# A recommendation kernel: out1 steps, look-ups and compares in other periods, VectorE's side operations ahead of a product

### What does this kernel compute?

```python
e = stack([tbl_f[ids[:, f]] for f in range(39)], axis=1)         # 2048 x 39 x 16
x = e
outs = []
for W in (W0, W1):                                                # 128 x 39*39, 128 x 128*39
    inter = (x[:, :, None, :] * e[:, None, :, :]).reshape(B, last * 39, 16)
    x = einsum('bid,hi->bhd', inter, W)
    outs.append(x.sum(axis=-1))
z = concatenate(outs, axis=-1)                                    # out0, out1
h = relu(concatenate([z, dense_ctx], axis=1) @ W_top1 + b_top1)
h = relu(h @ W_top2 + b_top2)
y = h @ W_top3
```

### What does the change do?

The out1 steps of a tile begin one period earlier and are cut into other portions. The eight compares of a tile stand in three periods rather than two, and the look-up, its reduce, and the transfers tied to it move from period 2 (and 6) to 3 (and 7). On VectorE the order within a chunk was low half, product, other operations; it becomes low half, other operations, product. The low square of chunk 4 moves behind that chunk's low half.

```diff
-COMPARE_AT = {(0, 0): 0, (0, 1): 1, (0, 3): 2, (0, 4): 3, (1, 0): 4, (1, 1): 5, (1, 3): 6, (1, 4): 7}
-
-OUT1 = {(6, 0): (0, 0, 6), (6, 1): (0, 6, 13), (7, 0): (0, 13, 19), (7, 1): (0, 19, 26), (8, 0): (0, 26, 32), (8, 1): (0, 32, F),
-        (9, 0): (1, 0, 6), (9, 1): (1, 6, 13), (10, 0): (1, 13, 19), (10, 1): (1, 19, 26), (11, 0): (1, 26, 32), (11, 1): (1, 32, F)}
+COMPARE_AT = {(0, 2): 0, (0, 3): 1, (0, 5): 2, (1, 0): 3, (1, 4): 4, (2, 0): 5, (2, 2): 6, (2, 4): 7}
+LOOK_AT = 3
+
+OUT1 = {(5, 1): (0, 0, 15), (6, 1): (0, 15, 18), (7, 0): (0, 18, 20), (7, 1): (0, 20, 22), (8, 0): (0, 22, 30), (8, 1): (0, 30, F),
+        (9, 0): (1, 0, 7), (9, 1): (1, 7, 15), (10, 0): (1, 15, 22), (10, 1): (1, 22, 30), (11, 0): (1, 30, 35), (11, 1): (1, 35, F)}
...
-                there, t = ahead(it, p, 2)
-                if there and (not isinstance(it, int) or it * PAIR + t + 1 < TILES):
-                    load_idb(it, t + 1, 0)
-                there, t = ahead(it, p, 3)
+                there, t = ahead(it, p, LOOK_AT)
                 if there:
+                    if not isinstance(it, int) or it * PAIR + t + 1 < TILES:
+                        load_idb(it, t + 1, 0)
                     put_fields(it, t)
...
-            def make(it, k, c, more):
-
-                low(it, k, c)
-                if c + 2 < CH:
-                    multiply(it, k, c + 2)
+            def follow(it, k, c, more):
+
+                if c + RING < CH:
+                    multiply(it, k, c + RING)
                 elif more:
-                    multiply(it, k + 1, c + 2 - CH)
+                    multiply(it, k + 1, c + RING - CH)
...
                 for c in range(CH):
                     if more:
+                        low(it, k, c)
                         if c == 4:
                             square_low(it, k)
-                        make(it, k, c, after)
                     for (at, place), chunk in COMPARE_AT.items():
...
-                    look, t = ahead(it, p, 2)
+                    look, t = ahead(it, p, LOOK_AT)
                     if look and c == 3:
                         keep_looked(it, t, 0)
...
+                    if more:
+                        follow(it, k, c, after)
...
-                look, t = ahead(it, p, 2)
+                look, t = ahead(it, p, LOOK_AT)
                 if look:
                     look_up(it, t, 0)
```

More of the change, by code:

```diff
@@ L637, in _ @@
             multiply(0, 0, 1)
-            def make(it, k, c, more):
-                low(it, k, c)
-                if c + 2 < CH:
-                    multiply(it, k, c + 2)
+            def follow(it, k, c, more):
+                if c + RING < CH:
+                    multiply(it, k, c + RING)
                 elif more:
-                    multiply(it, k + 1, c + 2 - CH)
+                    multiply(it, k + 1, c + RING - CH)
             for c in range(CH):
+                low(0, 0, c)
                 if c == 4:
                     square_low(0, 0)
-                make(0, 0, c, True)
+                follow(0, 0, c, True)
             def period(it, p):
```

### Where does the old version spend its time?

How to read it: one execution, slowest core, us unless ns; L and a number is a source line. 1 busy time by engine, 2 the same in 40 slices (tenths; PEclk the granted TensorE clock), 3 DMA queues, 4 the chain that set the end, 5 groups by cost and what they waited for, 6 DMA issues and landing times.

```text
span 803.5 us, 16758 instructions
## 1 busy us (share of the span) xinstructions
PE 691.7 (86%) x5568; PEld 586.9 (73%) x5568; DVE 638.0 (79%) x1061; ACT 540.7 (67%) x1163; POOL 516.4 (64%) x488
## 2 busy tenths in 40 slices
PE   1305856999899998999899998999899999999897
PEld 1304645888788886888688887888688878888786
DVE  4619779798978999698978899798978897888800
ACT  3014756776867787577867786777767786788742
POOL 6777777777777777777777777777777781000000
PEclk9999978999999999999999999999999999999999
DMA  7289979577859787596959696687949695864000
GB/s 179 47 135 242 168 206 134 127 136 175 131 135 161 161 157 161 117 146 140 141 126 152 148 169 150 144 146 154 146 115 156 136 154 118 156 142 132 1 5 1
DMA packets 209048, 109.46 MB, mean 136 GB/s; under 512 B 175596, under 2 KB 185001, under 8 KB 208886
## 3 DMA queue, kind: packets, MB, share of 16 engines
q1 hardware_dynamic: 193170, 104.52, 62.8%
q0 software_dynamic: 15488, 4.00, 7.3%
q10 hardware_dynamic: 356, 0.52, 0.3%
HBM read 99.00 MB, written 9.97 MB: 136 GB/s over the span
## 4 chain that ended last, share of the span: by engine, by line
PE 49%; POOL 15%; DVE 14%; issue 11%; ACT 5%; DMA 3%; SPq 1%; DVEq 0%; ACTq 0%; POOLq 0%
POOL emb L418 15%; PE acc L786 11%; DVE lo L607 7%; PE px L739 7%; PE px L740 6%; PE mid L767 6%; PE px L741 6%; PE acc L803 3%; DVE onehot L575 3%; PE acc L814 3%; ACT hi L432 2%; DVE ring L602 2%; PE mid L749 2%; PE px L734 2%; PE mid L754 1%
## 5 line engine op out<-in xcount | busy, mean ns | idle before, releaser
L418 POOL DMA_INDIRECT emb<-in_tbl,idx x484 | 516.2, 1067 | 150.2 <-issue 146.1
L432 ACT ACTIVATE hi<-ring 128x512 fp32r<-128x512 f32 x384 | 232.0, 605 | 144.7 <-DVE ring L602 79.7
L607 DVE TENSOR_TENSOR lo<-ring,hi 128x512 fp32r<-128x512 f32 x384 | 262.4, 683 | 64.1 <-ACT hi L432 63.2
L602 DVE TENSOR_TENSOR ring<-ops 128x512 f32<-128x512 f32 x384 | 269.2, 701 | 43.8 <-DMA ops<-eT 25.9
L739 PE MATMUL px<-hi,w0h 128*128 128x512 f32 x384 | 164.2, 428 | 2.3 <-DVE lo L607 2.3
L786 PE MATMUL acc<-gram,w1T 128*128 128x128 f32 x1248 | 158.4, 278 | 0.0
L786 PEld LDWEIGHTS acc<-gram,w1T 128*128 128x128 f32 x1248 | 149.5, 191 | 11.2 <-issue 7.7
L740 PE MATMUL px<-hi,w0l 128*128 128x512 f32 x384 | 157.0, 409 | 0.0
L741 PE MATMUL px<-lo,w0h 128*128 128x512 f32 x384 | 155.4, 405 | 0.0
L432 ACT ACTIVATE gram<-mid 128x960 f32<-128x960 f32 (+1 forms) x128 | 83.4, 711 | 43.0 <-PE mid L767 43.0
L767 PE MATMUL mid<-diag,xT 64*128 64x160 f32 x1024 | 88.1, 311 | 26.2 <-ACT diag L505 20.7
(11 more groups left out here) (67 smaller groups left out, 604.8 us busy)
## 6 DMA issues: line engine op xcount, KB each, us to landing
ops<-eT SPq DMA_DIRECT2D x465, 156.0 KB
emb<-in_tbl,idx POOLq DMA_INDIRECT x484, 5.8
ops<-eT SPq DMA_DIRECT2D x155, 44.0 KB
eT<-emb SPq DMA_DIRECT2D x14, 312.0 KB
eT<-emb SPq DMA_DIRECT2D x14, 296.0 KB
idb<-in_idsT SPq DMA_DIRECT2D x16, 256.0 KB
w1T<-in_W1T SPq DMA_DIRECT2D x1, 2496.0 KB
ops<-eT SPq DMA_DIRECT2D x24, 78.0 KB
```

The lines of the kernel that those rows point to most:

```text
L418: pool.indirect_dma_start(out=emb[:, n, f, :], out_offset=None, in_=tables[f], in_offset=bass.IndirectOffsetOnAxis(ap=idx[:, n, f:f + 1], ...
L432: return act.activation(dst, src, ACT.Copy)
L602: dve.tensor_tensor(ring[c % RING][:, :], ops[:, b, n, columns(k)], ops[:, b, m, columns(k)], ALU.mult).then_inc(product, 1)
L607: dve.tensor_tensor(lo[:, c, :], ring[c % RING][:, :], hi[:, c, :].bitcast(F32), ALU.subtract).then_inc(lo_ready, 1)
```

### How long did it take before?

| | before |
|---|---|
| median of 3 runs | 804.41 us (802.98 to 805.16) |
| the profiled execution | 805.3 us, span 803.5 us, granted TensorE clock 0.972 |
| TensorE busy | 691.7 us, 86% |
| VectorE busy | 638.0 us, 79% |
| ScalarE busy | 540.7 us, 67% |
| GpSimd busy | 516.4 us, 64% |
| VectorE in low halves, products, compares | 262.4, 269.2, 66.4 us |

### What was expected?

It took TensorE as close to the bound, busy 85.14 of 89.00 us a pass. Savings of 1.5 + 0.7 - 0.4 = 1.8 us plus half of 1.65 us of clock made 2.6; seven passes, 18 us, less 1 us tail: 787 us, range 773 to 799.

### What happened to the run time?

The kernel now needs 3.6% more time.

The changed kernel takes 832.72 us (831.41 to 835.1) against 804.65 us before: slower by a factor of 1.0356, 95% interval 1.0328 to 1.0384. The forecast was 787 us. The profiled execution spans 830.8 us, at a mean granted clock of 0.963 (0.972 before).

A forecast was written before the change was run, and what follows sets the result against it.

The forecast's parts named there:

- the change adds no work: Whole kernel: the change only moves work, 15 of a tile's 39 out1 steps (about 3.8 us) going into period 5.
- one cost in its sum: Period 5: TensorE's wait for diag grows about 0.4 us, as the first compare now precedes the product ScalarE needs.
- The gain that was forecast: Seven steady passes: 2.6 us saved in each, 18 us in all, against 1 us more in the tail; 787 us.
- The 1.48 us wait behind period 5: TensorE's wait for VectorE's low square at the first product after period 5; it should vanish, counted as 1.5 us a pass.
- the sum had 1.8: Steady pass before any clock gain: 1.5 + 0.7 - 0.4 = 1.8 us saved, from low square, emb and diag waits.
- the clock, of which the sum counted half: Period 5, granted clock averaging 0.85: up to 1.65 us a pass (0.15 of 11 us) to gain, half counted.
- The term for the waits for emb: Look-ups: the reduce comes 0.7 us earlier, so most emb waits, 5.4 us in seven places, go; 0.7 us a pass.
- The rival that was named: Operations ahead of products delay ScalarE's high halves 0.2 us in each of 64 periods, nothing recovered: 817 us; slower, chance 0.07.

### Why was the prediction wrong?

The forecast was 787 us, 773 to 799, and faster with a chance of 0.87; measured were 832.7 us, after 804.7.

**The main cause is the moved broadcast of the ids.** The change moves the look-up from period 2 to 3 and takes the broadcast of the next tile's ids along, in SyncE's queue behind the twenty loads of ops (the operands of the products) of that period. Before, the ids left at 360.55 for compares at 381.94. Now SyncE first waits for the period's transposes, takes 7.97 us to issue the loads, and sends the ids at 348.69 for a compare whose turn came at 352.8; it ran at 356.95. VectorE waited for ids 57.9 us in 13 places (3.3 us before), TensorE's wait for VectorE's low square grew from 46.4 to 75.5 us, and six passes of eight periods took 93.3 us each on average instead of 88.8. With the broadcast alone put back to period 2 the changed kernel took 801.8 us, 31 us less. The kernel before, with this move alone, took 901.7 us. The step of the prediction that failed is that the change adds no work: it priced work, and had no term for a transfer that changes its place in a queue, though the diff shows the move.

**The second cause is the new order on VectorE, through GpSimd.** The prediction gave the order one cost in its sum: 0.4 us a pass, because the copy diag, which the correlation reads, would come later. With the broadcast put back, the new order took 801.8 us and the old one 782.9 us: 18.9 us. Diag was a small part of it: TensorE's wait for it in period 5 was 1.84 us with the new order and 1.65 us with the old. What grew were GpSimd's gathers, the indirect DMAs for the embeddings, which need no result of the low half or the product. The new order puts low square, compare and product in one run without a low half between them, and gathers that began under the low square of this run took about 2.0 us; the mean of a gather rose to 1.122 us against 1.008 us with the old order. A pass has 62, with 0.30 us between two: 88.2 us, for a pass that takes 84.7 us with the old order. GpSimd then sets the pace: 67% of the chain that ended last is gathers, against 15% before. It reaches TensorE through SyncE, which waited 95.4 us for gathers (0.2 us with the old order) before it could write their rows out and go on to the loads behind; ScalarE waited 19.1 us for one of these loads, that of the dense inputs, against 3.1 us. With the broadcast in period 2 and only the low square back ahead of the low half, the mean was 1.028 us and the kernel took 785.9 us. So the place of the low square is shown to cost 15.9 us; that it does so by way of the gathers is read from these waits. The prediction left GpSimd out. Its busy share of 64% looks like room, but the 0.30 us of issue between gathers are not in that share, and with them the gathers took 1.367 us each and 84.8 us of a pass of 88.7 already before.

The Trainium skill, page "SBUF — State Buffer", section "Who interferes with whom", says that a VectorE instruction with two SBUF inputs contends with a GpSimd instruction that reads SBUF, since its second input comes through a shared read interface. By that rule of the Trainium skill the product and the low square, which have both inputs in SBUF, hold up a gather, which reads its indices from SBUF, and the low half, which has one input in PSUM, does not. The trace agrees. With the broadcast in period 2 and the old order, these gathers (start, us) and VectorE instructions ran side by side:

```profile
292.44 0.94 POOL L419 DMA_INDIRECT emb<-in_tbl,idx  x1 [0.30 <-issue]
293.69 1.13 POOL L419 DMA_INDIRECT emb<-in_tbl,idx  x1 [0.30 <-issue]
295.13 1.02 POOL L419 DMA_INDIRECT emb<-in_tbl,idx  x1 [0.30 <-issue]
```

```profile
292.20 0.68 DVE L608 TENSOR_TENSOR lo<-ring,hi 128x512 fp32r<-128x512 f32 x1
292.92 0.70 DVE L603 TENSOR_TENSOR ring<-ops 128x512 f32<-128x512 f32 x1
293.52 0.48 DVE L576 TENSOR_SCALAR onehot<-idb,c 125x1024 bf16<-125x1024 f16 x1
293.92 0.68 DVE L608 TENSOR_TENSOR lo<-ring,hi 128x512 fp32r<-128x512 f32 x1
294.64 0.70 DVE L603 TENSOR_TENSOR ring<-ops 128x512 f32<-128x512 f32 x1
```

The gather that began under a low half took 0.94 us, as an undisturbed one. The one that began under a compare ended 0.82 us after the compare, and the one that began under a product 0.81 us after the product; so a compare holds a gather up too. With the new order a gather of 2.04 us began under the low square and ended 0.81 us after the product, 0.89 us after the next low half had begun. The Trainium skill's page has the later instruction blocked until the earlier one finishes; here that gather lay across the rest of a low square, a whole compare and a whole product.

**What cost less in the change than it seems.** With the ids late, as in the change, the order is worth 10.6 us (832.7 against 822.2 us), and a pass of 91.4 us, the shortest of the changed kernel, has room for its gathers, 85.9 us at a mean of 1.085 us. So the change itself was not limited by GpSimd; the limit showed once the ids were early. The 10.6 us came with shorter waits for the ids: with the old order VectorE waited 41.1 us for them, and TensorE 51.6 us for the low square.

**The gain that was forecast is real.** With the broadcast in period 2 and the old order on VectorE the rest of the change (out1 in period 5, compares over three periods, look-ups in periods 3 and 7) took 782.9 us, 21.9 us less than before, where the prediction had 17.4. The 1.48 us wait behind period 5 is gone from the steady passes, and a pass takes 84.7 us. The out1 table is worth 7.4 us of it with the new order: with the old table the kernel took 809.2 us, and the wait behind period 5 was 1.81 us. That the two gains lie so close is in part luck. Of the 4.0 us that a pass gained, 2.0 are idle time of TensorE, where the sum had 1.8 after taking off 0.4 for an order that this run does not have. Most of the rest is the clock, of which the sum counted half as a guess. It also placed the clock wrongly, by a window that runs 3.6 us into period 6. Before, period 5 (389.38 to 399.42 us) ran at the upper of the two clock levels and the 3.4 us behind it at the lower (window, its length, busy us of TensorE, weight loads, VectorE, ScalarE and GpSimd, granted clock, DMA share, GB/s):

```profile
389.38:399.42 10.04, 6.90 (x46) 5.28 (x44) 9.50 (x18) 8.77 (x21) 8.21 (x7) 1.00 0.97 97
399.60:403.00 3.40, 3.40 (x9) 2.62 (x10) 3.33 (x7) 2.04 (x5) 2.49 (x3) 0.50 0.96 198
```

With the broadcast in period 2 and the old order the pass looked at kept the upper level throughout. The term for the waits for emb, the embeddings that the look-up's reduce completes, came out in the steady passes of the changed kernel: TensorE waited 0.60 us for them in each such pass before and not at all after. The total still rose from 5.4 to 8.0 us, by one wait of 7.7 us in the start-up.

**The rival that was named, ScalarE's high halves 0.2 us late in every period, was not it.** In the changed kernel ScalarE's wait for the ring, the products that it copies out, grew from 79.7 to 131.7 us, which looks like it. With the broadcast put back it was 81.0 us with the new order: a sign of VectorE's wait for ids, not of the order.

### What carries over to other kernels?

When a change moves a step to another period, list every transfer that moves with it, and ask of each what stands ahead of it in the issuing queue now: the waits there, the issue time of each transfer, the bytes. An engine's busy share says little of how close it is to its limit where each instruction has a gap that nothing can fill; count instructions times busy time plus gap against the period. And an order on one engine can cost those that depend on it little and still slow an engine that depends on none of it: compare the mean of that engine's instructions between the two traces.

### What did the runs show of the hardware?

SyncE takes about 0.4 us to issue a load: 7.97 us for the twenty loads of ops, and the ids behind them in its queue left only then. The Trainium skill, page "DMA: Bandwidth & Descriptors", section "Issuing engines are not separate DMA queues", calls the time to initiate a DMA usually small relative to the DMA. For a single one the trace agrees: the issue of the ids took 0.36 us, and the compare that waited for them ran 8.3 us after it began. Twenty issues in a row took about as long as that.

TensorE's clock can fall or stay after the same wait. In the changed kernel with the broadcast of the ids back in period 2 and the low square back ahead of the low half, two passes had the same wait of 1.84 us for diag, the copy that the correlation reads, in period 5; the correlation behind it took 2.41 us in one and 1.36 us in the other. The windows around them, columns as above, the first at a mean granted clock of 0.86, in part at the lower of the two levels, the second at 1.00, the upper one throughout:

```profile
298.00:310.24 12.24, 10.40 (x68) 8.96 (x67) 10.16 (x17) 8.87 (x21) 9.50 (x10) 0.86 0.79 150
384.00:395.08 11.08, 9.24 (x70) 7.86 (x69) 9.36 (x17) 9.15 (x22) 8.34 (x10) 1.00 0.88 143
```

What decides between the two was not tried.
